# One DMA a pair for the gate rows, later weight loads and a new order of the pieces in a small language-model tower

## The edit

Of the two DMAs that brought the gate rows of a pair (one for each half of the partitions) one is left, whose source has three dimensions. The group of loads of constants and weights waits for the second gather of batch 3 in place of the last one of batch 2, and the gathers are issued in order of batch and tile. `rotate_weights` works on four pairs at a time, and `up` waits for the half it needs. The store of batch 1 moves ahead of the gate rows of batch 3. The lists of pieces of all engines are reordered (that of ScalarE, and parts of the others, are left out here).

```diff
--- before.py
+++ after.py
@@ -215,7 +215,7 @@
             sp.dma_start(id_cols[:, :], ids).then_inc(ids_in, 16)
             sp.dma_start(id_bc[edge, :], id_row.to_broadcast([EDGE, BATCHES * SEQ])).then_inc(rows_in, 16)
             sp.dma_start(conv_w[:, :, :].rearrange("p c o -> p (c o)"), conv_chunks).then_inc(conv_in, 16)
-            sp.wait_ge(gathered[2][TILES - 1], 16)
+            sp.wait_ge(gathered[3][1], 16)
             sp.dma_start(rows_raw[:, :], rows_bc.to_broadcast([PARTS, 2 * H])).then_inc(bc_in, 16)
             sp.dma_start(last_sb[0:H, :], last_rows[0:1, :].to_broadcast([H, PAIRS * F + E])).then_inc(last_in, 16)
             sp.dma_start(last_sb[H:2 * H, :], last_rows[1:2, :].to_broadcast([H, PAIRS * F + E])).then_inc(last_in, 16)
@@ -229,9 +229,8 @@
                 for pair in range(SPREAD if b == 0 else 0, PAIRS):
                     if b > 0:
                         sp.wait_ge(gated_made, (b - 1) * PAIRS + pair + 1)
-                    for a in range(2):
-                        sp.dma_start(gate_bc[pair][a * H:(a + 1) * H, :], gate_rows[b, 2 * pair + a:2 * pair + a + 1, :].to_broadcast([H, SEQ])
-                                     ).then_inc(gate_in[pair], 16)
+                    rows = gate_rows[b, 2 * pair:2 * pair + 2, :].unsqueeze(1).to_broadcast([2, H, SEQ])
+                    sp.dma_start(gate_bc[pair], rows).then_inc(gate_in[pair], 16)
 
             def store(b):
                 sp.wait_ge(out_made, b + 1)
@@ -240,10 +239,10 @@
             load_gates(0)
             load_gates(1)
             load_gates(2)
+            store(1)
             load_gates(3)
             store(0)
             store(2)
-            store(1)
             store(3)
             for b in range(BATCHES):
                 sp.wait_ge(out_stored[b], 16)
@@ -312,30 +311,30 @@
             gather(1, 0)
             gather(1, 1)
             gather(1, 2)
+            gather(1, 3)
             gather(2, 0)
-            gather(1, 3)
             gather(2, 1)
-            gather(2, 3)
-            gather(3, 1)
             pool.wait_ge(const_made, 3)
             inverse_deviation(0, 0)
             gather(2, 2)
+            gather(2, 3)
             gather(3, 0)
+            gather(3, 1)
             gather(3, 2)
             gather(3, 3)
+            inverse_deviation(0, 1)
+            inverse_deviation(1, 0)
+            rotate_gate()
             pool.wait_ge(bc_in, 16)
             add_beta(0)
-            rotate_gate()
-            inverse_deviation(1, 0)
-            inverse_deviation(0, 1)
             inverse_deviation(0, 2)
+            add_beta(1)
             inverse_deviation(1, 1)
-            add_beta(1)
             inverse_deviation(0, 3)
             inverse_deviation(1, 2)
             add_beta(2)
+            add_beta(3)
             inverse_deviation(1, 3)
-            add_beta(3)
             inverse_deviation(2, 0)
             write_y(0)
             inverse_deviation(2, 1)
...
@@ -631,6 +630,8 @@
             def up(b, pair):
                 n = b * PAIRS + pair
                 pe.wait_ge(gated_made, n + 1)
+                if b == 0 and pair % (PAIRS // 2) == 0:
+                    pe.wait_ge(w1_made, 2 * (pair // (PAIRS // 2) + 1))
                 if n > 1:
                     pe.wait_ge(hidden_made, 2 * (n - 1))
                 for a in range(2):
@@ -686,17 +688,16 @@
             turn_tile(2, 2)
             convolve(1, range(2, FULL + 1))
             turn_tile(2, 3)
+            turn_convolution(1)
             pe.wait_ge(s_max_made, 1)
             attend(0)
-            turn_convolution(1)
             turn_tile(3, 0)
+            keep_clock(2)
             turn_tile(3, 1)
-            keep_clock(1)
+            convolve(2, range(FULL + 1))
             turn_tile(3, 2)
-            convolve(2, range(FULL + 1))
+            turn_convolution(2)
             turn_tile(3, 3)
-            turn_convolution(2)
-            keep_clock(2)
             keep_clock(2)
             pe.wait_ge(hv_made, 1)
             pe.wait_ge(z2_ones, 2)
@@ -713,59 +714,56 @@
             pe.wait_ge(logits_made, 1)
             turn_gates(0)
             keep_clock(4)
+            turn_z1(2)
             pe.wait_ge(spread_made, 1)
             pe.wait_ge(h0_saved, BATCHES)
             spread_gates()
+            pe.wait_ge(f2_read, 2)
+            pe.wait_ge(s_max_made, 2)
+            up(0, 0)
             pe.wait_ge(hv_made, 2)
             pe.wait_ge(fold_made, 1)
             pe.wait_ge(ffn_in, 16)
             begin_down(0)
             pe.wait_ge(att_made, 1)
             attend(1)
-            pe.wait_ge(w1_made, 2)
-            pe.wait_ge(f2_read, 2)
-            pe.wait_ge(s_max_made, 2)
-            up(0, 0)
             up(0, 1)
             up(0, 2)
+            up(0, 3)
             down(0, 0)
             down(0, 1)
             down(0, 2)
-            turn_z1(2)
-            up(0, 3)
+            down(0, 3)
             pe.wait_ge(z1_t_made, 3)
...
@@ -789,9 +789,11 @@
             down(1, 7)
             up(2, 0)
             up(2, 1)
+            up(2, 2)
             pe.wait_ge(hv_made, 4)
             turn_z2(3)
-            up(2, 2)
+            pe.wait_ge(att_made, 4)
+            fold_experts(1)
             up(2, 3)
             pe.wait_ge(gates_t_made, 3)
             gate(3)
...
@@ -1014,7 +1014,7 @@
                     dve.wait_ge(spread_ps, pair + 1)
                     gate_rows_now = spread_banks[pair][:, :]
                 else:
-                    dve.wait_ge(gate_in[pair], 32 * gates_loaded(b, pair))
+                    dve.wait_ge(gate_in[pair], 16 * gates_loaded(b, pair))
                     gate_rows_now = gate_bc[pair]
                 nc.vector.tensor_tensor(gated[:, pair, :], gate_rows_now, z2_t[b % 2][:, :], ALU.mult).then_inc(gated_made, 1)
 
@@ -1032,81 +1032,83 @@
                 dve.wait_ge(out_stored[b - 2], 16)
                 nc.vector.tensor_tensor(y_out[b % 2][:, :, :], att_neg[:, :, :], h1_beta[b][:, :, :], ALU.add).then_inc(out_made, 1)
 
-            def rotate_weights():
+            def rotate_weights(part):
                 dve.wait_ge(last_in, 16 * 2)
                 dve.wait_ge(w1_in, 16)
+                some = slice(part * PAIRS // 2, (part + 1) * PAIRS // 2)
                 for a in range(2):
                     rows = slice(a * H, a * H + ONE)
-                    nc.vector.tensor_tensor(w1_sb[rows, :, :].rearrange("p e f -> p (e f)"),
-                                            w1_sb[rows, :, :].rearrange("p e f -> p (e f)"), last_sb[rows, 0:PAIRS * F],
+                    nc.vector.tensor_tensor(w1_sb[rows, some, :], w1_sb[rows, some, :],
+                                            last_sb[rows, 0:PAIRS * F].rearrange("p (e f) -> p e f", e=PAIRS)[:, some, :],
                                             ALU.subtract).then_inc(w1_made, 1)
 
-            replicate_scores()
+            numbered = fill_ones()
+            make_spread()
             copy_windows(0, 1)
-            numbered = fill_ones()
-            finish_edges()
             dve.wait_ge(dve_chain, clipped)
             mark_edges(0)
+            finish_edges()
             copy_windows(0, 3)
+            make_folds()
             mark_edges(1)
-            make_folds()
+            replicate_scores()
             mark_edges(2)
+            mark_edges(3)
             copy_windows(1, 1)
             norm_h0(0)
             copy_windows(1, 3)
             make_z1(0)
-            mark_edges(3)
             copy_windows(2, 1)
             scores(0)
             make_probs(0)
-            rotate_weights()
+            norm_h0(1)
             finish_attention(0)
+            norm_h1(0)
             copy_windows(3, 1)
-            norm_h1(0)
-            norm_h0(1)
+            make_z1(1)
             make_z2(0)
             norm_h0(2)
-            make_z1(1)
-            make_spread()
+            rotate_weights(0)
             dve.wait_ge(dve_chain, numbered)
             dve.wait_ge(gates_zero, 1)
             choose_experts(0)
             weigh_experts(0)
+            make_z1(2)
             scores(1)
+            gate_z2(0, 0)
             make_probs(1)
-            gate_z2(0, 0)
             gate_z2(0, 1)
             gate_z2(0, 2)
-            make_z1(2)
+            gate_z2(0, 3)
+            rotate_weights(1)
             finish_attention(1)
-            gate_z2(0, 3)
+            gate_z2(0, 4)
             norm_h1(1)
-            gate_z2(0, 4)
             gate_z2(0, 5)
             make_z2(1)
+            norm_h0(3)
             gate_z2(0, 6)
             gate_z2(0, 7)
-            norm_h0(3)
             choose_experts(1)
+            weigh_experts(1)
             scores(2)
-            weigh_experts(1)
+            make_z1(3)
             make_probs(2)
-            make_z1(3)
-            finish_attention(2)
             gate_z2(1, 0)
             gate_z2(1, 1)
             gate_z2(1, 2)
+            finish_attention(2)
+            norm_h1(2)
```

(69 more changed lines are left out.)

## The program it belongs to

```python
# tok: x is (4, 512) ids; emb (50257, 64)
idx = jnp.clip(x[..., None] + offsets, 0, INP_SIZE - 1)      # nine neighbours
h = jnp.einsum('btkh,ohk->bto', emb[idx], W) + b
# attention on layernorm(h)
g = jnp.matmul(inp, W)
e = (g @ a1)[:, :, None] + (g @ a2)[:, None, :]
e = jnp.where(e > 0, e, 0.01 * e)
h = h + jax.nn.elu(jnp.matmul(softmax(e), g))
# experts on x = layernorm(h)
topk_vals, topk_idx = jax.lax.top_k(x @ gate_w + gate_b, 2)
topk_w = jax.nn.softmax(topk_vals)
r = jax.nn.relu(jnp.einsum('bsh,ehf->bsef', x, w1) + b1)
expert_out = jnp.einsum('bsef,efh->bseh', r, w2) + b2
moe = sum over the two chosen of topk_w * expert_out
h = h + layernorm(x + moe) * gamma + beta
```

## Where the time went without the edit

| what | value |
|---|---|
| time, median of 3 runs | 158.99 us (158.42 to 161.02) |
| the profiled execution's own time | 158.73 us |
| its span | 156.9 us |
| TensorE busy (matmul) | 134.3 us, 86% |
| VectorE busy | 101.8 us, 65% |
| ScalarE busy | 62.0 us, 40% |
| GpSimd busy | 41.7 us, 27% |
| moved by DMA | 15.58 MB, 99 GB/s |
| VectorE idle before the gate product, until a DMA of gate rows | 14.9 us in 13 waits |
| gate rows back from memory | 60 DMAs of 128 KB, 3.0 us from issue to landing |

### Profiler output for the unedited kernel

The page is one execution under the profiler, slowest core; times in us unless marked ns, Lnnn a source line. Parts: engine busy times, 40 slices in busy tenths (PEclk is TensorE's granted clock), DMA queues, the critical chain, the costliest instruction groups (busy, mean ns, idle before and its releaser), DMA issues.

```text
span 156.9 us, 2446 instructions
## 1 busy us (share of the span) xinstructions
PE 134.3 (86%) x795; PEld 76.2 (49%) x795; DVE 101.8 (65%) x378; ACT 62.0 (40%) x132; POOL 41.7 (27%) x53
## 2 busy tenths in 40 slices
PE   0998894799999999999979699999899898899720
PEld 0985562588767562473912366572345222322320
DVE  3987566647989889969654978957967114620342
ACT  2114353043533226656326065442762625651500
POOL 4877785001620002220000400001930700000370
PEclk9999999699999999999999999999999999999975
DMA  4577847950000156000046600026620046600011
GB/s 104 119 221 219 233 146 198 312 215 4 0 0 0 58 170 183 5 2 0 13 138 206 191 0 0 8 59 200 205 78 0 8 130 206 215 22 0 0 59 46
DMA packets 7904, 15.58 MB, mean 99 GB/s; under 512 B 1732, under 2 KB 2500, under 8 KB 7876
## 3 DMA queue, kind: packets, MB, share of 16 engines
q1 hardware_dynamic: 6416, 10.51, 21.5%
q0 software_dynamic: 1280, 4.72, 10.4%
q10 hardware_dynamic: 196, 0.21, 0.5%
HBM read 14.77 MB, written 0.66 MB: 98 GB/s over the span
## 4 chain that ended last, share of the span: by engine, by line
PE 43%; DMA 18%; issue 17%; POOL 12%; DVE 5%; ACT 2%; SPq 1%; DVEq 0%; POOLq 0%
PE bank L638 10%; PE bank L650 8%; DMA win<-gate_rows 8%; POOL win L264 8%; PE bank L567 5%; DMA win<-in_emb,window_at 5%; PE bank L600 5%; DMA gate_rows<-gates_t 3%; POOL ln_rstd L271 3%; PE bank L549 2%; PE bank L643 2%; DVE gated L1019 2%; PE bank L616 2%; DMA out<-y_out 1%; PE bank L657 1%
## 5 line engine op out<-in xcount | busy, mean ns | idle before, releaser
L416 ACT ACTIVATE hidden<-bank 128x512 f32<-128x512 f32 x64 | 34.3, 600 | 33.8 <-PE bank L638 29.1
L638 PE MATMUL bank<-gated,w_sb 64*128 64x512 f32 x128 | 34.8, 626 | 3.8 <-DVE gated L1019 2.7
L271 POOL TENSOR_TENSOR ln_rstd<-ln_var,minus_half 128x4 f32<-128x4 f32 x12 | 13.5, 1123 | 90.9 <-DVE ln_var L918 90.9
L1019 DVE TENSOR_TENSOR gated<-win,z_t 128x512 f32<-128x512 f32 x30 | 20.5, 700 | 15.0 <-DMA win<-gate_rows 14.9
L650 PE MATMUL bank<-hidden,ffn_raw 128*64 128x512 f32 x128 | 29.7, 600 | 0.0
L638 PEld LDWEIGHTS bank<-gated,w_sb 64*128 64x128 f32 x128 | 11.8, 185 | 17.8 <-DVE gated L1019 10.5
L264 POOL DMA_INDIRECT win<-in_emb,window_at x16 | 16.8, 1051 | 5.7 <-issue 4.5
L650 PEld LDWEIGHTS bank<-hidden,ffn_raw 128*64 128x64 f32 x128 | 8.3, 136 | 19.0 <-issue 13.0
L600 PEld LDWEIGHTS bank<-hv,probs 128*128 128x128 f32 x128 | 14.6, 192 | 1.4 <-issue 1.4
L600 PE MATMUL bank<-hv,probs 128*128 128x65 f32 x128 | 15.0, 275 | 0.2
L549 PE MATMUL bank<-ident,win 128*128 128x128 f32 x64 | 10.4, 289 | 4.7 <-DMA win<-in_emb,window_at 4.6
(11 more groups left out here) (121 smaller groups left out, 176.6 us busy)
## 6 DMA issues: line engine op xcount, KB each, us to landing
win<-gate_rows SPq DMA_DIRECT2D x60, 128.0 KB, 3.0
ffn_raw<-in_ffn_cols SPq DMA_DIRECT2D x1, 544.0 KB, 10.9
last_sb<-in_last_rows SPq DMA_DIRECT2D x2, 260.0 KB, 6.7
w_sb<-in_w SPq DMA_DIRECT2D x1, 512.0 KB, 9.9
out<-y_out SPq DMA_DIRECT2D x4, 128.0 KB, 2.0
win<-in_emb,window_at POOLq DMA_INDIRECT x16, 4.0
turned_raw<-in_turned_small ACTq DMA_DIRECT2D x1, 176.5 KB, 3.5
conv_w<-in_conv_chunks SPq DMA_DIRECT2D x1, 160.0 KB, 2.8
```

The lines of the kernel that those rows point to most:

```text
L271: pool.tensor_tensor(t["rstd"][:, :], t["var"][:, :], minus_half[:, :], ALU.pow).then_inc(rstd_made[n], 1)
L416: act.activation(hidden[:, 2 * (n % HIDDEN_PAIRS) + a, :], up_banks[2 * (n % 2) + a][:, :], ACT.Relu).then_inc(hidden_made, 1)
L638: nc.tensor.matmul(up_banks[2 * (n % 2) + a][:, :], w1_sb[half, pair, :], gated[half, pair, :], start=True, stop=True).then_inc(up_ps, 1)
L1019: nc.vector.tensor_tensor(gated[:, pair, :], gate_rows_now, z2_t[b % 2][:, :], ALU.mult).then_inc(gated_made, 1)
```

## On the chip

The kernel now needs 52.2% more time.

The changed kernel took 242.83 us (239.48 to 243.35) against 160.0 us of the kernel before: a ratio of 1.522, with a 95% interval of 1.495 to 1.549. The profiled execution took 242.44 us, with a span of 240.6 us and a mean granted clock of 0.782.

A forecast was written before the change was run, and what follows sets the result against it. It took the kernel as bound by TensorE fed through three waits; 2 us from the opening, 2.2 us from gate loads and 0.8 us from layernorm, store and reordering made 5 us off 158.99, so 154.0 us, range 149.5 to 158.5 us.

The forecast's parts named there:

- The step on the gate loads: Gate-row loads: one DMA a pair brings a pair from 1.47 to near 1.0 us, giving back 2.2 us.
- The way to the other side: Gates gain nothing as one 256 KB DMA issues as long as two; later weights and rotation cost: 161.5 us; slower 0.11.
- The opening: TensorE's start: four more gathers before the weights take 3 us off the wait, 0.5 us of clock; net 2 us.
- the 1.5 us taken back: VectorE after 40 us, 8.89 of 10 us busy: weight rotation (2.47 us) moved there in halves costs about 1.5 us.

## Review

### Why the prediction was wrong

**The main cause of the outcome.** The single DMA of a pair has a source of 2 experts x 64 repeats x 512 columns. Its first dimension has two entries, and its work ran on two of the sixteen DMA engines, where each of the two DMAs before had 64 entries in front and, by its share of up to 0.74 and its count of small packets, ran on all sixteen. A pair of gate rows came every 5.2 us in place of 1.47 us, at 50 GB/s. With the two DMAs put back alone, all else of the change kept, the kernel took 155.2 us; with the single DMA put alone into the kernel before it took 257.8 us. With a first dimension of 4 entries, by two copies of each row in device memory, a pair came every 2.60 us (179.7 us in total), with 16 entries every 1.02 us (163.8 us in total). The Trainium skill, page "DMA: Bandwidth & Descriptors", section "Why a DMA increments its semaphore by 16 and not by 1", states how many engines a DMA uses: the largest number up to 16 that divides the slowest dimension of both sides. The traces agree at 2, 4 and 16 entries of the source, with a DMA share of 0.13, 0.26 and 1.04 of 16 engines while the loads ran, which is 2.1, 4.2 and all sixteen; the first dimension of the other side, 128 partitions, was not varied.

**The step on the gate loads is the one that failed.** I forecast that one DMA a pair would bring the pace from 1.47 to near 1.0 us and give back 2.2 us, since the engines were busy only 0.47 at 142 GB/s and the issue of two DMAs seemed the brake. That took for granted that the one DMA would use the same engines. It used two: a pair came every 5.2 us, and VectorE waited 107.9 us for gate rows in place of 14.9. The diff had the sign of it: the two `to_broadcast` forms differ in their first dimension, 64 against 2, and I read the sizes (128 KB twice, 256 KB once) and not the shapes. One DMA of 256 KB can reach the forecast pace: with 16 entries in front a pair came every 1.02 us, with an issue of 0.60 us. There the engines were full (a share of 1.04) and moved 257 GB/s, so the 302 GB/s that I had worked out for full engines were too many. That the issue of two DMAs was the brake before is not shown by this. Nor did the pace make a faster kernel there (163.8 us): writing the copies took 4.3 us a batch in place of 2.0, and what else the loss is made of was not tried.

**The way to the other side was put too small.** I named a slower outcome, 161.5 us, from an issue of twice the length and from later weights. The first issue of the changed kernel took 0.62 us, where two issues before took 1.10 us. Only the later ones lasted up to 7.2 us: the third of the first series took 3.07 us, the fourth and fifth 5.00 and 5.05 us, the pace at which pairs arrive. With 16 entries in front the median issue was 0.60 us for the same 256 KB, so the long issue is an effect of the two engines and not a cause. The traces show no harm from the later weights: they were issued from 29.3 us on in place of 21.9, and the first half of their rotation ran at 39.3 us without a wait for them.

**The opening was right in kind and too small.** I forecast 3 us off the wait for a gathered tile, 0.5 us of clock, and 1.5 us taken back by the rotation of the weights on VectorE, 2 us in all. I counted four more gathers ahead of the weights; the diff has three (SyncE waited for the eleventh gather issued, and now waits for the fourteenth). The wait was gone, the clock between 20 and 40 us was 1.00 in place of 0.92 and 0.91, and the gates of the first batch were written at 45.98 us in place of 50.83: 4.85 us. What was mis-sized, as far as the traces show, is first the rotation. Only its first half, 1.40 us of VectorE in place of 2.47, ran in front of that point (the second ran at 61.16 us, amid the waits for gate rows). From 33 us until the gates were turned the chain of work that ended last was TensorE's in both kernels, and no rotation was on it. Without the 1.5 us taken back the forecast would have been 3.5 us. Where the other 1.35 us come from was not taken apart; one difference is that VectorE no longer stood 3.31 us for the weights.

**What the rest of the change is worth stays open.** With the two DMAs put back, and all else of the change kept, the kernel took 155.23 against 159.13 us of the kernel before, ratio 0.984 with an interval of 0.959 to 1.010. The 154.0 us that I forecast for the whole change lie near this, but that is no success of the forecast: 2.2 of its 5 us were to come from the single DMA, which this kernel does not have. The gain is not clear of the noise either, and no run tells how much of the 4.85 us of the opening reaches the end.

**Why 3.7 us a pair became 83 us.** Before, a series of eight pairs took about 10 us to issue, and the steps from batch to batch of 22 to 26 us held it together with the attention of the next batch. At 5.2 us a pair a series of eight alone takes 41.6 us, and the steps became 44 us. TensorE, busy 12.48 of 29 us in one of these stretches, had a granted clock of 0.58 to 0.65; four expert products took 2.08 us there in place of 1.13 us. What the clock adds to the end was not measured by itself; the chain of work that ended last gives 56% of the span to the gate loads, in place of 8% before, and 19% to TensorE.

### What to carry to other kernels

Before two DMAs are joined into one, look at the first dimension of both sides (only that of the source was varied here): a new small dimension in front, as the pair was here, can leave most DMA engines without work, though bytes and rows stay the same. In a profile this looks like a low and steady rate, here 50 GB/s at a share of 0.13, with a consumer that waits at equal distances. And loads that were 8% of the chain at 1.47 us a pair were 56% of it at 5.2 us: before a cheap transfer is reshaped, work out what the kernel would take if it were several times slower.

### What the runs showed of the hardware that I had not expected

The pace went with the first dimension: 5.20, 2.60 and 1.02 us for 256 KB at 2, 4 and 16 entries, which is 50, 101 and 257 GB/s. From 2 to 4 it doubles; from 4 to 16 it grows by 2.5, not by 4. The engines were full at 16 entries (a share of 1.04 at 257 GB/s between 79 and 84 us), so each moved 16 GB/s, against 25 GB/s at 2 and 4: each packet took longer when more engines read gate rows at once. What held them back is open. A rate for full engines that is worked out from a stretch in which they are half busy (142 GB/s at 0.47, so 302 GB/s) came out too high.

The issue of a DMA can last as long as the transfers ahead of it hold it up. The same instruction took 0.50 to 7.19 us, median 4.31, in the changed kernel (durations in ns: min/median/max):

```profile
L233 SPq DMA_DIRECT2D win<-gate_rows x30: 497/4314/7187, 47.6 to 204.8; - x30
```

And in the kernel with 16 entries:

```profile
L234 SPq DMA_DIRECT2D win<-gate_rows x30: 514/597/979, 51.0 to 135.3; - x30
```

Its median is 0.60 us for the same 256 KB. In the changed kernel the first two issues took 0.62 and 0.51 us, and only from the third on did they stretch to the pace of the arrivals. A long issue is no evidence of a costly instruction until one knows what was still under way ahead of it.
